# A two-layer gated kernel with routed experts: 64-slot tiles in the second expert layer, and two moves around the first

## The chip, the core and the metric

The kernel runs on one core of a Trainium2 chip. The metric is the device time of one execution in microseconds (us). The profile takes one execution apart by engine: TensorE (PE, with its weight loads as PEld), VectorE (DVE), ScalarE (ACT), GpSimd (POOL), and the DMA queues that the sync engine (SP), ScalarE and GpSimd issue to.

## The reference, cut to what matters

Sixteen batches of 128 tokens, 256 wide (2,048 tokens), pass through two layers. Layer 1 is a long convolution with gating and then a mixture of 32 experts, four for each token, with biases. Layer 2 is cross attention and then a mixture of 32 experts of inner width 96, where each token keeps only as many of its eight best experts as it takes to reach a cumulated weight of 0.8:

```python
cum = jnp.cumsum(renorm, axis=-1)
num_keep = jnp.minimum(jnp.sum((cum < THRESHOLD).astype(jnp.int32), axis=-1) + 1, TOP_K)
...
def body(acc, params):
    w_gu, w_d, ce = params
    gu = x @ w_gu.T
    g, u = jnp.split(gu, 2, axis=-1)
    h = jax.nn.silu(g) * u
    return (acc + h @ w_d.T * ce[:, None], None)
```

The sum over experts is dense in the reference. On the seeded inputs its router keeps 8,192 token-expert pairs in layer 1 and 6,637 in layer 2; the counts for the 32 experts of layer 2 lie between 134 and 292. A kernel needs to compute only these.

## The kernel before, in words

Each expert layer has a `prepare(m)` and an `experts(m)` on each engine (m is 0 for the first layer, 1 for the second). `prepare` normalises the rows, writes them to a table in DRAM, computes the router, the mask and the combine weights `cw`, and builds a table of tiles: each expert gets `n_tiles` tiles of 128 slots (one more than the number of multiples of 128 that its count exceeds), and the table gives each tile its expert and its first slot. `cw` and, in layer 1, the ranks `dest` are written into the table of rows beside the row.

`experts` then runs over pairs of tiles in a software pipeline, two pairs to a loop body. The number of bodies comes from the tile count at run time: (tiles - 32 + 3) // 4 + 8. Eight steps stand unrolled ahead of the loop, and after it come up to six for the drain. For pair v:

- VectorE `mark` (L1404) compares slot numbers with the expert's counts, and TensorE `find_rows` (L971) multiplies the marks with the expert's slice of `find`; VectorE `index` (L1413 to L1423) makes row numbers of it.
- GpSimd `gather` (L574) fetches 128 rows for each of the two tiles by an indirect DMA.
- TensorE `x_turn` (L980) transposes them, ScalarE copies them, TensorE `gate_up` multiplies with the tile's expert (L998; in layer 1 with two bias products, L996), ScalarE and VectorE apply the activation, TensorE `h_turn` (L1006) and `down` (L1013) follow, VectorE `weigh` (L1460, L1464) scales.
- GpSimd `add_rows` sends the two results out: in layer 1 into `y_table` (L587), in layer 2 with an accumulating DMA into `acc[0]` and `acc[1]` (L590), where each waits for the one before it on the same accumulator.

In one TensorE step w stand `find_rows` of pair w-1, `x_turn` of w-3, `gate_up` of w-4, `h_turn` of w-5 and `down` of w-6. GpSimd gathers pair w-1 and sends out pair w-6. At the head of a TensorE step one call (`experts_of`) loads the experts of all its pairs into registers, twelve in the steady state.

Around the first expert loop stand two more pieces of work. At the end of `prepare(0)`, TensorE transposes `cw` (L953, 16 products) and ScalarE copies it to `lgT_b` (L742); TensorE's `experts(0)` waits for these copies (`cwt`), and `bias` after the loop (L1048) uses them. And the sync engine rearranges the residual `X` through DRAM: after the table rows, `cw` and `dest` are issued, 16 DMAs write `x_moved` (L345), and when they have landed one reads it back into `X` (L348). VectorE's `add_rows` after the loop (L1501, L1504) waits for that.

## Time and profile before

| | us |
|---|---|
| three timed runs | 807.27, 811.50, 811.53 (median 811.5) |
| the profiled execution, own time | 810.92 |
| its span, first to last instruction | 809.2 |
| first `find_rows` of layer 1, of layer 2 | 198.91, 556.53 |
| last pair of accumulating DMAs issued from | 785.58 |
| indirect gathers and write-outs, layer 1 | 80 and 80 |
| the same, layer 2 | 68 and 68 |

Over the span PE is busy 68%, DVE 62%, POOL 65%, ACT 28%. A line of a timeline gives the start, the time, the engine, the kernel line, the output and inputs by the program's names, the number of instructions merged, and in brackets how long the engine sat idle before it and what ended that; "issue" is idle time that no semaphore explains. A merged line's time reaches to the modelled end of its last matmul, so the next line can start before it: the distance from start to start is the time that TensorE spent.

### The profile page before, as it was taken

How to read it: one execution, taken by the hardware profiler on the slowest of the kernel's cores; microseconds unless marked ns; L12 is line 12 of the kernel's file. 1: busy time of each engine (PE TensorE's matmuls, PEld its weight loads, DVE VectorE, ACT ScalarE, POOL GpSimd, SP SyncE). 2: the span in 40 equal slices, each digit the busy share in tenths (PEclk: the TensorE clock that was granted, in tenths of full speed). 3: DMA queues.
4: the chain of work that ended last, by engine and by line, in shares of the span. 5: the costliest groups of instructions: out<-in, count | busy, mean ns of one | idle time of the engine just before them, and what ended most of it. 6: DMA issues, size and time to landing. Idle time of an engine off the chain costs nothing.

```text
span 809.2 us, 12676 instructions
## 1 busy us (share of the span) xinstructions
PE 550.8 (68%) x2636; PEld 422.6 (52%) x2637; DVE 505.6 (62%) x1508; ACT 225.1 (28%) x674; POOL 525.9 (65%) x513
## 2 busy tenths in 40 slices
PE   3989995964587788788871576635866766676620
PEld 1444553843476666666650465523755655565520
DVE  5899996494487887877852566286645454444222
ACT  4441110131343433333320445301422222222200
POOL 5789995040477777777765985102688888888770
PEclk9999997567699999999995798557898799889775
DMA  8980021305522322222327934742344444443438
GB/s 282 397 333 0 1 77 79 104 14 101 174 87 89 94 74 84 84 80 85 94 90 266 405 131 144 238 97 48 75 69 67 69 72 75 68 67 61 66 41 311
DMA packets 51056, 96.96 MB, mean 120 GB/s; under 512 B 18500, under 2 KB 39621, under 8 KB 48720
## 3 DMA queue, kind: packets, MB, share of 16 engines
q1 hardware_dynamic: 30256, 62.35, 22.0%
q0 software_dynamic: 20736, 34.23, 19.1%
q8 instruction: 12, 0.20, 0.1%
q14 instruction: 20, 0.16, 0.1%
q10 hardware_dynamic: 32, 0.02, 0.0%
HBM read 72.96 MB, written 33.05 MB: 131 GB/s over the span
## 4 chain that ended last, share of the span: by engine, by line
DVE 23%; PE 21%; issue 20%; POOL 13%; DMA 13%; DVEq 5%; ACT 2%; POOLq 1%; SPq 0%; ACTq 0%
PE bank L867 7%; DMA acc<-X,idx_y 6%; POOL acc L590 5%; POOL X L574 3%; PE bank L998 3%; DVEq L294 3%; DVE scratch L1464 2%; DVE xn L1415 2%; DVE found L1418 2%; POOL wts L619 2%; DMA X<-table,idx_x 2%; PE bank L877 2%; DMA scratch<-table,idx_x 1%; DVE vT L1442 1%; PE bank L1013 1%
## 5 line engine op out<-in xcount | busy, mean ns | idle before, releaser
L590 POOL DMA_INDIRECT acc<-X,idx_y x68 | 108.5, 1595 | 24.8 <-issue 16.5
L574 POOL DMA_INDIRECT scratch<-table,idx_x x80 | 83.7, 1046 | 51.9 <-DVE idx_x L1421 25.2
L971 PE MATMUL bank<-big,toep 128*128 x296 | 56.2, 317 | 66.2 <-issue 38.0
L587 POOL DMA_INDIRECT y_table<-scratch,idx_y x80 | 80.6, 1008 | 28.5 <-issue 15.9
L867 PE MATMUL bank<-scratch,toep 128*128 128x512 f32 x192 | 89.6, 614 | 6.1 <-ACT toep L667 3.6
L574 POOL DMA_INDIRECT X<-table,idx_x x68 | 71.3, 1048 | 33.2 <-issue 18.0
L971 PEld LDWEIGHTS bank<-big,toep 128*128 128x128 f32 x296 | 44.5, 210 | 88.7 <-issue 87.5
L998 PE MATMUL bank<-wts,scratch 128*128 x320 | 82.8, 387 | 0.0
L1013 PE MATMUL bank<-wts,mixed 128*128 (+1 forms) x296 | 82.8, 406 | 0.0
L1404 DVE TENSOR_SCALAR toep<-iota_f,base,starts 16x128 f32<-16x128 f32 x148 | 47.2, 363 | 40.6 <-issue 38.1
L998 PE MATMUL bank<-wts,X 128*128 x272 | 63.5, 389 | 0.0
L1460 DVE SCALAR_TENSOR_TENSOR idx_y<-X 128x2 int32 (+1 forms) x34 | 5.4, 160 | 91.8 <-DMA acc<-X,idx_y 77.9
L867 PEld LDWEIGHTS bank<-scratch,toep 128*128 128x128 f32 x192 | 35.2, 195 | 49.8 <-issue 34.2
L998 PEld LDWEIGHTS bank<-wts,scratch 128*128 128x128 f32 x320 | 56.8, 196 | 5.8
L1013 PEld LDWEIGHTS bank<-wts,mixed 128*128 128x128 f32 (+1 forms) x296 | 54.9, 206 | 5.6 <-issue 0.4
L998 PEld LDWEIGHTS bank<-wts,X 128*128 128x128 f32 x272 | 56.4, 237 | 0.2
L980 PE MATMUL bank<-ident,X 128*128 128x128 f32 x136 | 26.7, 329 | 39.6 <-DMA X<-table,idx_x 39.4
L772 ACT ACTIVATE vT<-fold 128x256 f32<-128x256 f32 x40 | 16.7, 416 | 107.7 <-DVE fold L1432 107.7
L760 ACT ACTIVATE X<-X (+1 forms) x68 | 11.6, 206 | 113.6 <-DMA X<-table,idx_x 113.0
L1230 DVE TENSOR_TENSOR prod<-bank,cols 128x512 f32<-128x512 f32 x64 | 40.9, 679 | 2.4 <-PE bank L867 2.4
L980 PEld LDWEIGHTS bank<-ident,X 128*128 128x128 f32 x136 | 17.5, 163 | 46.4 <-DMA X<-table,idx_x 46.4
L980 PE MATMUL bank<-ident,scratch 128*128 128x128 f32 x160 | 26.3, 289 | 15.8 <-DMA scratch<-table,idx_x 15.8
(250 smaller groups left out, 1238.8 us busy)
## 6 DMA issues: line engine op xcount, KB each, us to landing
wts<-in_experts SPq DMA_DIRECT2D x4, 3072.0 KB, 20.2
wts<-in_experts SPq DMA_DIRECT2D x4, 2560.0 KB, 9.4
wts<-y_table SPq DMA_DIRECT2D x8, 1024.0 KB, 12.2
table<-big SPq DMA_DIRECT2D x8, 512.0 KB, 3.6
cols<-in_ctx_cols SPq DMA_DIRECT2D x4, 512.0 KB, 7.5
big<-in_ctx_rows SPq DMA_DIRECT2D x4, 512.0 KB, 8.1
wts<-rev SPq DMA_DIRECT2D x4, 512.0 KB, 10.0
acc<-no_row SPq DMA_DIRECT2D x1, 2048.0 KB
```

The lines of the kernel that those rows point to most:

```text
L294: _, values = nc.values_load_multi_w_load_instructions(tab_i[0:1, ds(2 * v, 2 * pairs)], engines=(engine,), min_val=0, max_val=NE - 1, ski ...
L574: g.indirect_dma_start(out=xt[:, p, t, :], out_offset=None, in_=table[m], in_offset=bass.IndirectOffsetOnAxis(ap=idx_x[:, p, t:t + 1], axi ...
L587: g.indirect_dma_start(out=y_table, out_offset=to, in_=y[:, p, t, :], in_offset=None, bounds_check=end, oob_is_err=False).then_inc(s[f"sc{ ...
L590: g.indirect_dma_start(out=acc[t], out_offset=to, in_=y[:, p, t, :], in_offset=None, bounds_check=end, oob_is_err=False, compute_op=ALU.add)\
L772: a.activation(sig[:, p, :, :], gmin[:, p, :, :], ACT.Sigmoid, scale=ALPHA).then_inc(s["sig"], 1)
L867: mm = t_.matmul(bank[n][:, :], toep[:, p, (lh - k) * P:(lh - k + 1) * P], kv[:, p, k, half * 512:(half + 1) * 512], start=(k == 0), stop= ...
L971: mm = t_.matmul(bank[1][:, t * WT:(t + 1) * WT], marks[:, p, t, :], big[:, ds(e[t] * WT, WT)], start=True, stop=True)
L980: mm = t_.transpose(bank[0][:, (t * KB + k) * P:(t * KB + k + 1) * P], xt[:, p, t, k * P:(k + 1) * P], ident[:, :])
L998: mm = t_.matmul(dst, xT[:, p, (t * KB + k) * P:(t * KB + k + 1) * P], wts[:, ds(e[t] * width + k * 2 * I, 2 * I)], start=(m == 1 and k == ...
L1013: mm = t_.matmul(bank[6 + p][:, t * D:(t + 1) * D], hT[0:I, p, t, :], wts[0:I, ds(e[t] * width + 4 * I, D)], start=True, stop=True)
L1230: v.tensor_tensor(prod[:, lh, half * 512:(half + 1) * 512].rearrange("p (n j) -> p n j", j=G), bank[n][:, :].rearrange("p (n j) -> p n j", ...
L1404: last = v.tensor_scalar(marks[0:NT, p, t, :], iota_f[0:NT, :], base[0:NT, ds(2 * v_ + t, 1)], starts[:, ds(e[t], 1)], ALU.add, ALU.is_ge)
```

## The change

Three things. In layer 2 the table of tiles counts units of 64 slots (`UNIT`), and a tile of 128 slots holds two units, each with its own expert: `marks_2`, `xT_2` and `hT_2` hold, for each unit, a full 128-column weight block in which the columns of the other unit are zero, and `find_rows`, `gate_up` and `down` run once for each unit and accumulate. TensorE loads four experts ahead of each of these three instead of twelve at the head of the step. The number of bodies in layer 2 becomes (units - 32 + 7) // 8 + 4. The zeros are set by a memset of all of `scratch` on GpSimd. In both layers the table's columns come from two products instead of one. Second, the transposes of `cw` and their copies stand behind `experts(0)`. Third, the sync engine issues `x_moved` and its return right behind the table's rows, ahead of `cw` and `dest`.

```diff
+    UNIT = (P, P // 2)
+    UMAX = (2 * P, 3 * P)
...
-        frow = sb("frow", [NT, P + D])
-        base = sb("base", [P, SMAX])
+        base = sb("base", [P, UMAX[1]])
+        frow = base[0:NT, :]
+        marks_2 = scratch[:, 0:8 * P].rearrange("p (s t u n) -> p s t u n", s=2, t=2, u=2)
+        xT_2 = scratch[:, 8 * P:24 * P].rearrange("p (s c u n) -> p s c u n", s=2, c=2 * KB, u=2)
+        hT_2 = scratch[:, 24 * P:32 * P].rearrange("p (s t u n) -> p s t u n", s=2, t=2, u=2)
...
+        def bodies_of(eng, m):
+            more = eng.value_load(cnt_i[0:1, 0:1], min_val=0, max_val=TOK * TOPK[m] // UNIT[m])
+            units = BODY * P // UNIT[m]
+            return (more + (units - 1)) // units + NE // units
...
@@ sync: experts(m), behind the stores of the table's rows
+                if m == 0:
+                    moved = x_moved.rearrange("(t i b) d -> b i t d", t=NT, i=G)
+                    for b in range(NB):
+                        sp.dma_start(moved[b], X[b * G:(b + 1) * G, :].rearrange("p (t d) -> p t d", t=NT))\
+                            .then_inc(s_moved, 16)
+                    sp.wait_ge(s_moved, 16 * NB)
+                    sp.dma_start(X[:, :], x_moved.rearrange("(p b) d -> p (b d)", b=NB)).then_inc(s_moved, 16)
@@ (the same lines are taken from behind the store of dest)
...
@@ gpsimd: experts(m)
-                g.memset(toep[:, :, :], 0.0).then_inc(s_marks, 1)
+                if m == 0:
+                    g.memset(toep[:, :, :], 0.0).then_inc(s_marks, 1)
                 pool.wait_ge(N[m]["tbw"], 32)
                 if m == 1:
+                    g.memset(scratch[:, :], 0.0).then_inc(s_marks, 1)
                     pool.wait_ge(s["init"], 16 * (NT + 1))
...
@@ scalar: experts(1)
+                    for u in range(2):
+                        of = slice(u * P // 2, (u + 1) * P // 2)
+                        last = a.activation(xT_2[:, p, :, u, of],
+                                            bank[0][:, :].rearrange("p (c n) -> p c n", c=2 * KB)[:, :, of], ACT.Copy)
+                    last.then_inc(s["xt"], 1)
@@ (keep_weights and h_turned are split in the same way)
+                if m == 1:
+                    act.wait_ge(s_marks, 2)
...
@@ tensor: prepare(m); the cw transposes, for m == 0, are taken from behind this product
-                t_.matmul(bank[6][:, :], ones[:, :], spread[:, :, :].rearrange("p n q -> p (n q)"), start=True, stop=True)\
-                    .then_inc(s["tp"], 1)
+                for n in range(2):
+                    mm = t_.matmul(bank[6 + n][:, 0:UMAX[m]], ones[:, :], one_hot_2[:, n * UMAX[m]:(n + 1) * UMAX[m]],
+                                   start=True, stop=True)
+                mm.then_inc(s["tp"], 1)
@@ tensor: experts(m)
-                    pe.wait_ge(N[m]["cwt"], NCH)
@@ tensor: find_rows, m == 1
+                        for n in range(4):
+                            t, u = divmod(n, 2)
+                            mm = t_.matmul(bank[1][:, t * WT:(t + 1) * WT], marks_2[:, p, t, u, :],
+                                           big[:, ds(e[n] * WT, WT)], start=(u == 0), stop=(u == 1))
@@ tensor: gate_up, m == 1
+                        for n in range(4):
+                            t, u = divmod(n, 2)
+                            for k in range(KB):
+                                mm = t_.matmul(bank[2 + p][:, t * 2 * P:t * 2 * P + 2 * I], xT_2[:, p, t * KB + k, u, :],
+                                               wts[:, ds(e[n] * width + k * 2 * I, 2 * I)],
+                                               start=(u == 0 and k == 0), stop=(u == 1 and k == KB - 1))
@@ tensor: down, m == 1
+                        for n in range(4):
+                            t, u = divmod(n, 2)
+                            mm = t_.matmul(bank[6 + p][:, t * D:(t + 1) * D], hT_2[0:I, p, t, u, :],
+                                           wts[0:I, ds(e[n] * width + 4 * I, D)], start=(u == 0), stop=(u == 1))
@@ tensor: step
+                    if m == 0:
+                        e = experts_of(PE, first, pairs - max(over - 1, 0))
+                    def of(lag):
+                        if m == 1:
+                            return experts_of(PE, v - lag, units=4)
@@ tensor: behind experts(0)
+            for t in range(NT):
+                c, n = divmod(t, TPC)
+                mm = t_.matmul(bank[c][0:NE, n * P:(n + 1) * P], cw[:, t * NE:(t + 1) * NE], ident[:, :], start=True, stop=True)
+                if n == TPC - 1:
+                    mm.then_inc(N[0]["cwp"], 1)
+            pe.wait_ge(N[0]["cwt"], NCH)
@@ (scalar: the four copies to lgT_b stand behind experts(0) likewise)
...
@@ vector: prepare(m); the later steps work on C_ = 3 columns of units instead of 2
-                wide = one_hot_2[:, 0:NE * (NT - 1)].rearrange("p (e n) -> p e n", e=NE)
+                W = TOK // UNIT[m] - 1
+                wide = one_hot_2[:, 0:NE * W].rearrange("p (e n) -> p e n", e=NE)
@@ vector: mark
+                    if m == 1:
+                        for n in range(4):
+                            t, u = divmod(n, 2)
+                            last = v.tensor_scalar(marks_2[0:NT, p, t, u, u * P // 2:(u + 1) * P // 2], iota_f[0:NT, 0:P // 2],
+                                                   base[0:NT, ds(4 * v_ + n, 1)], starts[:, ds(e[n], 1)], ALU.add, ALU.is_ge)
```

## Rows read from the trace of the kernel before

**Rows 1.** The page: shares of the chain of work that ended last, by engine.
```profile
DVE 23%; PE 21%; issue 20%; POOL 13%; DMA 13%; DVEq 5%; ACT 2%; POOLq 1%; SPq 0%; ACTq 0%
```

**Rows 2.** Timeline, GpSimd, second loop, the first write-out: start us, us, instruction [idle before].
```profile
579.86 1.63 POOL L590 DMA_INDIRECT acc<-X,idx_y  x1 [0.30 <-PE bank L980]
```

**Rows 3.** Timeline, TensorE matmuls, steps 6 to 8 of the second loop.
```profile
576.39 1.03 PE L1013 MATMUL bank<-wts,mixed 96*128 x4
578.33 0.71 PE L971 MATMUL bank<-big,toep 128*128 x4 [0.91 <-issue]
578.88 0.60 PE L980 MATMUL bank<-ident,X 128*128 128x128 f32 x4
579.32 1.47 PE L998 MATMUL bank<-wts,X 128*128 x8
580.62 0.38 PE L1006 MATMUL bank<-ident,skipv 128*96 128x128 f32 x2
580.84 1.03 PE L1013 MATMUL bank<-wts,mixed 96*128 x4
581.70 0.61 PE L971 MATMUL bank<-big,toep 128*128 x4
...
587.12 0.71 PE L971 MATMUL bank<-big,toep 128*128 x4 [1.98 <-issue]
```

**Rows 4.** Windows, both loops: length; busy PE, PEld, DVE, ACT, POOL; PEclk; DMA.
```profile
262.00:302.00 40.00, 32.18 (x186) 26.58 (x184) 32.33 (x108) 16.02 (x56) 30.84 (x31) 1.00 0.28 87
587.00:640.00 53.00, 35.55 (x180) 30.48 (x180) 25.96 (x92) 12.80 (x40) 43.24 (x33) 0.87 0.41 68
```

**Rows 5.** Timeline, TensorE, start of the second loop.
```profile
556.53 1.23 PE L971 MATMUL bank<-big,toep 128*128 x4 [3.59 <-DVE toep L1404]
...
567.94 2.77 PE L998 MATMUL bank<-wts,X 128*128 x8
570.50 1.07 PE L971 MATMUL bank<-big,toep 128*128 x4
```

**Rows 6.** Timeline, TensorE, start of the first loop.
```profile
198.91 0.71 PE L971 MATMUL bank<-big,toep 128*128 x4 [4.01 <-issue]
...
212.86 1.11 PE L980 MATMUL bank<-ident,scratch 128*128 128x128 f32 x4 [3.35 <-DMA scratch<-table,idx_x]
...
217.15 0.61 PE L971 MATMUL bank<-big,toep 128*128 x4
```

**Rows 7.** Timeline, VectorE, the first mark of each loop.
```profile
193.96 0.59 DVE L1404 TENSOR_SCALAR toep<-iota_f,base,starts 16x128 f32<-16x128 f32 x2 [2.63 <-issue]
...
555.79 0.59 DVE L1404 TENSOR_SCALAR toep<-iota_f,base,starts 16x128 f32<-16x128 f32 x2 [1.47 <-issue]
```

**Rows 8.** Timeline, the sync engine's DMA issues around the first preparation.
```profile
143.50 4.23 SPq L329 DMA_DIRECT2D table<-big  x4
176.82 0.56 SPq L338 DMA_DIRECT2D table<-fold  x1
...
181.33 21.93 SPq L345 DMA_DIRECT2D x_moved<-X  x16
207.36 0.36 SPq L348 DMA_DIRECT2D X<-x_moved  x1
```

**Rows 9.** Timeline: TensorE's transposes of `cw`; VectorE's first add of looked-up rows.
```profile
189.77 5.13 PE L953 MATMUL bank<-ident,fold 128*32 128x128 f32 x32
...
441.00 0.69 DVE L1504 TENSOR_TENSOR X<-X,wts 128x512 f32<-128x512 f32 x1 [13.05 <-POOL wts L619]
```

**Rows 10.** Timeline, second preparation: a step test on VectorE, a memset on GpSimd.
```profile
542.84 0.66 DVE L1347 TENSOR_TENSOR fold<-n_e,steps_f 128x480 f32<-128x480 f32 x1
...
550.14 1.16 POOL L605 MEMSET X<- 128x1280 f32 x1 [7.29 <-DMA table<-fold]
```

**Rows 11.** Timeline, GpSimd, end of the second loop.
```profile
762.83 1.63 POOL L590 DMA_INDIRECT acc<-X,idx_y  x1 [0.30 <-issue]
...
785.58 1.55 POOL L590 DMA_INDIRECT acc<-X,idx_y  x1 [1.15 <-DMA acc<-X,idx_y]
```

More of the change, by code:

```diff
@@ L796, in _ @@
             experts(0)
+            for c in range(NCH):
+                act.wait_ge(N[0]["cwp"], c + 1)
+                a.activation(lgT_b[:, :, c * TPC:(c + 1) * TPC, :],
+                             bank[c][0:NE, :].rearrange("e (t b i) -> e b t i", t=TPC, b=NB), ACT.Copy)\
+                    .then_inc(N[0]["cwt"], 1)
             def normalise(s, ready, into, free):
@@ L1366, in prepare @@
[L1366 to L1373 removed]
+                C_ = UMAX[m] // P
@@ L1389, in prepare @@
                 dve.wait_ge(s["tp"], 1)
-                v.tensor_copy(tab_i[:, :], bank[6][0:1, 0:SMAX])
-                v.tensor_copy(base[:, :], bank[6][:, SMAX:2 * SMAX])
-                link(v.tensor_scalar(place[:, :], bank[6][:, SMAX:2 * SMAX], tile_f[:, 0:1], None, ALU.add))
+                v.tensor_copy(tab_i[:, 0:UMAX[m]], bank[6][0:1, 0:UMAX[m]])
+                v.tensor_copy(base[:, 0:UMAX[m]], bank[7][:, 0:UMAX[m]])
+                if m == 0:
+                    link(v.tensor_scalar(place[:, :], bank[7][:, 0:UMAX[m]], tile_f[:, 0:1], None, ALU.add))
+                else:
+                    for u in range(2):
+                        of = slice(u * P // 2, (u + 1) * P // 2)
+                        last = v.tensor_scalar(place[of, 0:UMAX[m] // 2], bank[7][of, u:UMAX[m]:2], tile_f[of, 0:1],
+                                               float(-u * P // 2), ALU.add, ALU.add)
+                    link(last)
                 dve.wait_ge(s["pd"], 2)
```

141 lines of the change are left out of this document (71 added, 70 removed).

## The prediction

> **What bounds the kernel now.** I read the page first: the chain of work that ended last is spread over VectorE, TensorE, "issue", GpSimd and DMA [rows 1], so no engine bounds the whole, and each stage has to be read by itself. Then the timeline, engine by engine, of the stages that the change touches.
>
> The second expert loop hangs on GpSimd. Its first write-out starts at 579.86 [rows 2] and the one 28 pairs later at 762.83 [rows 11], 6.53 us for each pair. That is two gathers and two accumulating DMAs with 0.3 of idle "issue" before each; nothing else shows up in GpSimd's queue. In the same stretch GpSimd is busy 43.24 of 53 us and TensorE 35.55, part of it at a granted clock that averages 0.87 [rows 4]. Behind the last pair's gather the loop drains: the last five pairs take (785.58 - 762.83) / 5 = 4.55 us each, write-out behind write-out [rows 11].
>
> TensorE's own need can be read where it runs without a gap, in step 7 [rows 3], from start to start: `find_rows` 0.55, `x_turn` 0.44, `gate_up` 1.30, `h_turn` 0.22, `down` 0.86, in all 3.37. At the start of a loop body 587.12 - 581.70 - 3.27 = 2.15 us are added (idle 1.98, "issue") [rows 3]. So before, a body of two pairs asks 8.9 us of TensorE and 13.07 of GpSimd.
>
> The start of the first loop is slow for its kind. VectorE is idle 2.63 us of "issue" ahead of its first mark, where the second loop's is idle 1.47 [rows 7]; `find_rows` of pair 0 runs at 198.91, that is 7.6 us after the tables are ready at 193.96 - 2.63 = 191.33, and in the second loop 2.2 us after (556.53 against 555.79 - 1.47 = 554.32) [rows 5 to 7]. From find 0 to find 4 it takes 18.24 us [rows 6], the second loop 13.97 [rows 5]; inside it stands a wait of 3.35 us for a gather at 212.86 [rows 6]. Two things lie over this stretch: the `cw` transposes, 5.13 us from 189.77 [rows 9], with a last copy of 512 columns behind them (some 0.7 by VectorE's 0.66 for 480 [rows 10], so done at about 195.6), and the 16 residual DMAs, issued from 181.33 for 21.93 us, with the 2 MB return from 207.36 [rows 8].
>
> **The change, part by part.** *Pairs.* By the reference's routing on its own inputs, layer 2 needs 67 tiles of 128, which is 17 bodies or 34 pairs, as the 68 gathers show; in units of 64 it needs 120, which is (88 + 7) // 8 + 4 = 15 bodies, 30 pairs. Layer 1 keeps its 40. At GpSimd's price four pairs are worth 4 x 6.53 = 26.1 us.
>
> *TensorE in the second loop.* `find_rows`, `gate_up` and `down` double: each unit has its own full 128-column weight block and the same moving columns, so each product costs what it cost. Step: 2 x 0.55 + 0.44 + 2 x 1.30 + 0.22 + 2 x 0.86 = 6.08, and half of the 2.15 at the body's start: 7.16 us a pair. That is more than GpSimd's 6.53, so the bound moves to TensorE. Bounds: below it can't go under GpSimd's 6.53. Above: the twelve loads at a step's head now stand as three groups of four in the middle of the step. In step 7 twelve loads cost nothing visible, in step 6 there is 578.33 - 576.39 - 0.86 = 1.08 of "issue" [rows 3]; if such a gap came with every step on top, the pair would take 8.2. I take nothing for them, as in step 7, for four loads should hide where twelve did. The clock: I take the full one. The first loop kept it over 40 us with TensorE busy 32.18 of 40 [rows 4], and the new step is denser (12.2 of 14.3).
>
> What the array's clock would do otherwise: at the 0.87 of the second loop [rows 4] the step would be 6.08 / 0.87 + 1.08 = 8.1. The Trainium skill (TensorE: Matmul & The Clock Gate, HAM oscillation) says that a loop whose TensorE waits for DMA between bursts drops to the lower clock again and again; by it the drops of the second loop belong to its waits for gathers, and go as these waits go. The first loop at 1.00 agrees. By the rule the step is 7.16, by the old mean 8.1.
>
> *The second loop's fill.* In `prepare(1)` the step test on VectorE took 0.66 for 480 columns [rows 10]; 992 columns in it and in its sum add 1.1, the smaller widenings (about 700 columns of copies, tests and spread, at the same 1.4 ns, and a product of 768 columns in place of 512) some 1.4, and four marks in place of two 0.6 [rows 7]: 3.1. The memset of 4,096 columns, at 1.16 for 1,280 [rows 10], takes 3.7 on GpSimd from 550.14 on, done at 553.9, ahead of the first mark; I take 0 for it, and 3.7 as the bound if it held VectorE up. Then finds 0 to 3 run at the lower clock (1.23 each [rows 5]) and double: 4 x 1.2 = 4.8; the first `gate_up` took 2.56 at that clock [rows 5] and adds 1.3 to 2.6, I take 1.3, since denser work should bring the clock up inside it. Two more finds and `gate_up`s and one `down`, at the full clock [rows 3], add 1.1 + 2.6 + 0.86 = 4.6. In all the first `down` ends 13.8 later. Before it ended at 576.39 + 1.03 = 577.42 [rows 3] and its scaling, 512 columns or about 0.7, at 578.1, while GpSimd wrote out at 579.86 [rows 2]; this slack of 1.7 is used up. First write-out: 579.86 + 12.1 = 592.0; bounds 10 and 17 later.
>
> *The second loop's end.* 24 pairs at 7.16 are 171.8. The drain has 5 steps: two of 0.44 + 2.60 + 0.22 + 1.72 = 5.0 on TensorE, three at the old 4.6: 23.7. Last write-out pair: 592.0 + 171.8 + 23.7 = 787.5 against 785.58 [rows 11]: **+1.9 us**. So 26 us of pairs are paid for with 28: 12.1 in the fill, 15.1 in the steps (24 x 0.63), 1 in the drain. The other engines stay inside 7.16: VectorE was busy 25.96 of 53 and ScalarE 12.80 [rows 4], about 3.2 and 1.6 a pair, to which come two marks and four loads, and three small copies.
>
> *The transposes.* Ahead of the first loop, TensorE's wait for `cwt` falls away; what waits next is the first mark. Behind the loop, 16 products and the last copy take 5.1 + 0.7 = 5.8 us [rows 9, 10], then `bias`, two products of 256 columns, 0.9 to 1.7 by `down` [rows 3] at one clock or the other. VectorE adds `bias`'s sum first and the looked-up rows next, at 441.00 after 13.05 idle [rows 9]; the loop's last scaling ended before those 13 us, at 428 or earlier, so `bias`'s sum is there by about 435.5. Some 5 us of cover, cost 0. Without cover it would be 5.8.
>
> *The residual rows.* The table stores end at 143.50 + 4.23 = 147.73; 16 issues take 21.93 to 169.7; landed 4.1 later (203.26 to 207.36 before), at 173.8; the return is issued there. The sync engine then waits for `cw`, which it sent at 176.82 [rows 8], 3 us later: nothing is delayed in its queue. Behind it stand `dest` and, for GpSimd, the memset and the first gather. The 2 MB in flight can hold `cw` and `dest` up, but find 0 isn't through before 194, 12 us behind the issue of `dest` at 181: 0.
>
> *The first loop's head.* With both gone, I give it the second loop's pace: find 0 at 191.33 + 2.21 = 193.54, 5.4 earlier; to find 4 13.97 and 1.3 for the two bias products of 256 columns that only layer 1 has (at most 1.7, by `down`'s 0.43 for one [rows 3], doubled for the lower clock), 15.3 in place of 18.24: 2.9. **-8.3 us**, and the loop behind keeps its length. Bounds: at least 4.2, if find 0 needs behind the tables the 3.3 us that it took behind the copies (194.7); at most 5.4 + 4.3 = 9.7.
>
> *Sum.* -8.3 + 1.9 = -6.4. The profiled execution took 810.92 (span 809.2), which becomes 804.5; it stands 0.6 under the median of 811.5. I say 804.5, 0.9% under the median.
>
> **The rivals.**
>
> *GpSimd stays the bound.* Part of the 2.15 at a body's start is its twelve loads; with four, the step may shrink to 6.6. For it: step 7 has no gap. Against: 6.08 leaves only 0.9 a body for everything. 24 x 0.57 = 13.7 less: 791.
>
> *TensorE's sequencing is exposed (slower).* Place: the groups of four loads ahead of `gate_up` and `down`, and a clock that drops. Each 0.1 us a step costs 2.4; slower by over 0.5% begins at 7.16 + (815.6 - 804.5) / 24 = 7.62. At 7.75 it is 819. For it: the 1.08 in step 6, the mean clock of 0.87. Against: step 7 and the first loop.
>
> *The moves do less than they seem to.* The slow "issue" is not of the DMAs: only 4.2 us come, 804.5 + 4.1 = 809. For it: find 0 waited for copies in any case. Against: the second loop, 1.2 and 4.3 us quicker in the same code.
>
> The Trainium skill (Advanced Engine Details and Errata, Engine Queue Depths) gives TensorE a queue of 64 instructions, which would hide small groups of loads inside a step; the gap of 1.08 in step 6 shows that it doesn't always. By it the second rival has only its clock left.
>
> **How the numbers follow.** Chances: forecast 0.42 (its own range 799 to 811), GpSimd bound 0.19, sequencing exposed 0.20, small gain at the head 0.14, the rest 0.05. The range 789 to 818 holds the forecast, the quicker rival and most of the slower one. A measurement of this kernel can tell 0.5%, about 4 us, from no change. Faster by more than that (under 807.4): 0.33 + 0.19 + 0.06 = 0.58; within it: 0.08 + 0.08 + 0.05 = 0.21; slower: 0.15 + 0.01 + 0.05 = 0.21.
>
> **What would show it.** 60 gathers in layer 2; write-outs there 7.2 us apart, with GpSimd idle on VectorE's results, and TensorE at full clock; find 0 of layer 1 at 193 to 194 and find 4 by 209; the first accumulating write-out 9 us later behind find 0 of layer 2 than before; the residual issues from 147.7 to 170 with `cw` right at 177; VectorE's first residual add unmoved against the loop's end. The prediction is wrong if write-outs come every 6.6 or 7.7 us, or if find 0 of layer 1 moves by less than 4.

## The result: 784.4 us, 3.2% faster

The changed kernel takes 784.42 us (median of 4, 782.50 to 785.73) against 811.51 before (807.27 to 811.70); the ratio is 0.9685, 95% interval 0.9658 to 0.9711. That is 27 us less, where 7 were forecast and the range ended at 789. The profiled execution took 784.06 us (span 782.3), so the spans differ by 26.9.

The second loop first. GpSimd in the changed kernel, the first write-out, the one 24 pairs later, and the last pair's first (start us, us, instruction, [idle before]), for [rows 2, 11]:

```profile
576.04 1.63 POOL L598 DMA_INDIRECT acc<-X,idx_y  x1 [1.71 <-DVE X L1533]
...
732.78 1.62 POOL L598 DMA_INDIRECT acc<-X,idx_y  x1 [0.30 <-issue]
...
756.34 1.56 POOL L598 DMA_INDIRECT acc<-X,idx_y  x1 [0.77 <-DMA acc<-X,idx_y]
```

(732.78 - 576.04) / 24 = 6.53 us a pair, to the hundredth what it was, and "issue" of 0.30 ahead of it: the bound is still GpSimd's queue of DMAs. TensorE in the same loop, two step starts and what lies between, the second of them the start of a body's second step, which is where [rows 3] had the gap:

```profile
580.03 1.06 PE L991 MATMUL bank<-big,scratch 128*128 x8
580.93 0.60 PE L1005 MATMUL bank<-ident,X 128*128 128x128 f32 x4
581.37 2.77 PE L1021 MATMUL bank<-wts,scratch 128*128 x16
583.97 0.38 PE L1038 MATMUL bank<-ident,skipv 128*96 128x128 f32 x2
584.19 1.89 PE L1047 MATMUL bank<-wts,scratch 96*128 x8
585.92 1.06 PE L991 MATMUL bank<-big,scratch 128*128 x8
```

A step is 585.92 - 580.03 = 5.89 us, and no idle time stands in brackets at 585.92, where [rows 3] had 1.98. The windows of both loops (length; busy PE, PEld, DVE, ACT, POOL; PEclk; DMA share; GB/s), for [rows 4]:

```profile
245.00:285.00 40.00, 32.35 (x186) 27.13 (x187) 32.39 (x108) 16.04 (x56) 30.26 (x30) 1.00 0.28 85
580.00:633.00 53.00, 52.15 (x331) 48.77 (x331) 31.91 (x116) 18.04 (x74) 43.23 (x33) 1.00 0.47 80
```

TensorE is busy 52.15 of 53 us in the second loop and at the full clock (2.4 GHz), where it was 35.55 at 0.87. That looks like a TensorE bound; it isn't one. The first steps of the loop, 5.89 us each, run ahead of GpSimd's pairs; later ones wait for them, as these two starts of `find_rows` show, 6.55 us apart:

```profile
681.05 1.06 PE L991 MATMUL bank<-big,scratch 128*128 x8
...
687.60 1.06 PE L991 MATMUL bank<-big,scratch 128*128 x8
```

The start of the second loop, TensorE, for [rows 5], and of the first, for [rows 6]:

```profile
190.69 1.23 PE L996 MATMUL bank<-big,toep 128*128 x4 [3.97 <-DVE toep L1473]
...
204.73 0.61 PE L996 MATMUL bank<-big,toep 128*128 x4
...
546.87 2.10 PE L991 MATMUL bank<-big,scratch 128*128 x8 [4.44 <-DVE scratch L1468]
550.59 2.10 PE L991 MATMUL bank<-big,scratch 128*128 x8 [1.62 <-DVE X L1492]
...
560.80 3.48 PE L1021 MATMUL bank<-wts,scratch 128*128 x16
564.12 1.06 PE L991 MATMUL bank<-big,scratch 128*128 x8
```

VectorE's marks and the step test, for [rows 7, 10], and the sum of looked-up rows, for [rows 9]:

```profile
189.95 0.59 DVE L1473 TENSOR_SCALAR toep<-iota_f,base,starts 16x128 f32<-16x128 f32 x2 [1.74 <-issue]
...
428.33 0.69 DVE L1575 TENSOR_TENSOR X<-X,wts 128x512 f32<-128x512 f32 x1 [8.62 <-POOL wts L629]
...
530.17 1.19 DVE L1398 TENSOR_TENSOR fold<-n_e,steps_f 128x992 f32<-128x992 f32 x1
...
545.75 1.86 DVE L1468 TENSOR_SCALAR scratch<-iota_f,base,starts 16x64 f32<-16x64 f32 x8 [1.30 <-issue]
```

And the sync engine's issues, for [rows 8]:

```profile
140.39 4.23 SPq L337 DMA_DIRECT2D table<-big  x4
144.66 22.38 SPq L343 DMA_DIRECT2D x_moved<-X  x16
170.54 0.36 SPq L346 DMA_DIRECT2D X<-x_moved  x1
173.69 0.56 SPq L353 DMA_DIRECT2D table<-fold  x1
177.65 1.46 SPq L357 DMA_DIRECT2D table<-scratch  x1
```

From one landmark to the next the 26.9 us come out like this; "forecast" is the prediction's term, in the sixth entry 24 pairs at 7.16 less the old 182.97:

| stretch | before | after | change | forecast |
|---|---|---|---|---|
| start to first table store | 143.50 | 140.39 | -3.1 | 0 |
| to find 4 of loop 1 | 73.65 | 64.34 | -9.3 | -8.3 |
| to the sum of looked-up rows | 223.85 | 223.60 | -0.2 | 0 |
| to find 0 of loop 2 | 115.53 | 118.54 | +3.0 | +3.1 |
| to its first write-out (fill) | 23.33 | 29.17 | +5.8 | +9.0 |
| 28 or 24 pairs | 182.97 | 156.74 | -26.2 | -11.2 |
| last five pairs | 22.75 | 23.56 | +0.8 | +1.0 |
| to the end of the span | 23.62 | 25.96 | +2.3 | 0 |

The fifth and sixth entries carry 18 of the 20.5 us by which the sum missed. The first is scatter between executions (below). Of the last no experiment was made; it lies between 24.5 and 26.0 us in the nine profiles with units of 64, and between 23.4 and 24.5 in the ten without.

### The profile page after: what moved, and what is told of

Same layout as the page of the kernel before. It is cut to its first block, busy times and chain, and to the rows that moved or that the text cites. A ratio compares the mean times of both kernels' runs of the same rounds, so it can differ in the third digit from the quotient of the medians.

```text
span 782.3 us, 13801 instructions
## 1 busy us (share of the span) xinstructions
PE 595.2 (76%) x3032; PEld 470.6 (60%) x3033; DVE 507.6 (65%) x1525; ACT 235.7 (30%) x774; POOL 506.9 (65%) x497
## 4 chain that ended last, share of the span: by engine, by line
DVE 26%; PE 21%; issue 19%; POOL 13%; DMA 12%; DVEq 5%; ACT 3%; SPq 1%; POOLq 0%; ACTq 0%
DMA acc<-X,idx_y 5%; PE bank L1021 4%; DVEq L302 3%; DVE scratch L1533 2%; POOL acc L598 2%; POOL fold L514 2%; POOL X L582 2%; PE bank L1047 2%; DVE xn L1484 2%; POOL X L507 2%; DVE found L1487 2%; PE bank L991 2%; DMA X<-table,idx_x 2%; PE bank L1005 1%; DVE vT L1511 1%
## 5 line engine op out<-in xcount | busy, mean ns | idle before, releaser
L1021 PE MATMUL bank<-wts,scratch 128*128 x480 | 85.6, 332 | 2.2 <-issue 1.6
L1021 PEld LDWEIGHTS bank<-wts,scratch 128*128 128x128 f32 x480 | 78.1, 192 | 6.9 <-issue 6.8
L1030 PE MATMUL bank<-wts,scratch 128*128 x320 | 82.0, 385 | 0.0
L1030 PEld LDWEIGHTS bank<-wts,scratch 128*128 128x128 f32 x320 | 56.2, 194 | 5.6
L1047 PE MATMUL bank<-wts,scratch 96*128 x240 | 58.4, 388 | 0.2 <-issue 0.2
L996 PE MATMUL bank<-big,toep 128*128 x160 | 30.4, 317 | 34.5 <-DVE scratch L1492 19.9
L996 PEld LDWEIGHTS bank<-big,toep 128*128 128x128 f32 x160 | 23.0, 205 | 48.3 <-issue 48.2
L1533 DVE TENSOR_SCALAR X<-bank,X 128x256 f32<-128x256 f32 x60 | 26.3, 479 | 38.2 <-PE bank L1047 38.2
L1047 PEld LDWEIGHTS bank<-wts,scratch 96*128 96x128 f32 x240 | 44.5, 195 | 5.7 <-issue 0.4
L1052 PE MATMUL bank<-wts,mixed 128*128 x160 | 42.5, 391 | 0.0
L991 PE MATMUL bank<-big,scratch 128*128 x240 | 35.9, 297 | 8.5 <-DVE scratch L1468 4.4
L991 PEld LDWEIGHTS bank<-big,scratch 128*128 128x128 f32 x240 | 34.5, 209 | 11.6 <-issue 10.3
```

What stands on the lines that cost most here:

```text
L991: mm = t_.matmul(bank[1][:, t * WT:(t + 1) * WT], marks_2[:, p, t, u, :], big[:, ds(e[n] * WT, WT)], start=(u == 0), stop=(u == 1))
L996: mm = t_.matmul(bank[1][:, t * WT:(t + 1) * WT], marks[:, p, t, :], big[:, ds(e[t] * WT, WT)], start=True, stop=True)
L1021: mm = t_.matmul(bank[2 + p][:, t * 2 * P:t * 2 * P + 2 * I], xT_2[:, p, t * KB + k, u, :], wts[:, ds(e[n] * width + k * 2 * I, 2 * I)], s ...
L1030: mm = t_.matmul(dst, xT[:, p, (t * KB + k) * P:(t * KB + k + 1) * P], wts[:, ds(e[t] * width + k * 2 * I, 2 * I)], start=False, stop=(k = ...
L1047: mm = t_.matmul(bank[6 + p][:, t * D:(t + 1) * D], hT_2[0:I, p, t, u, :], wts[0:I, ds(e[n] * width + 4 * I, D)], start=(u == 0), stop=(u ...
L1052: mm = t_.matmul(bank[6 + p][:, t * D:(t + 1) * D], hT[0:I, p, t, :], wts[0:I, ds(e[t] * width + 4 * I, D)], start=True, stop=True)
```

## The experiments

All were timed beside the kernel before on the same chip; its medians there were 810.1 to 811.0 us. "Waits" rows below are of TensorE in 585 to 735 us: matmul line, what it waited for, us in all, times, longest. For the kernel before that view says

```profile
PE bank L980 <- DMA X<-table,idx_x: 28.3, 20, 3.4
PE bank L971 <- issue: 21.1, 12, 2.0
```

L971 is `find_rows`: one gap of some 2 us in each of the 12 bodies. It stands ahead of the body's second step: eight steps are unrolled, so in [rows 3] step 8, at 581.70, is the first of the loop, and step 9, at 587.12, is the second. The prediction, and some expectations below, call this place the body's start; "What makes the gap" shows what is there.

### Units and moves, each alone

`units_only` is the changed kernel with both moves undone.

> The changed kernel with both moves undone: layer 2 in units of 64 slots, but the combine weights are transposed ahead of the first expert loop and the residual rows are issued behind `dest`, as before the change. By the comparison of the two profiles the units give -15 us (fill +5.8, 24 intervals instead of 28 at 6.53 us -26.2, prepare(1) and marks +2.9, drain and tail about +2.8) and the moves -9 us, with some 3 us of the convolution stage not accounted for. Theory A (the convolution's 3 us is chance or an execution's own): median 811.5 - 15 = 796 us, that is 0.981 of before. Theory B (the 3 us come with the rows that now share memory with another tensor): about 793 us, and the first table store starts at 140.4 instead of 143.5. Rival (the moves are worth nothing and the units everything): 784 us.

`moves_only` is the kernel before with both moves.

> The kernel before with both moves and nothing else. Theory A: find 0 of layer 1 about 5 us earlier and find 4 about 9 us earlier against the first table store; nothing of it is lost later, so 811.5 - 9 = 802.5 us, 0.989 of before, and the first table store still at 143.5. Theory B: the same if the convolution's 3 us belong to the units' edit; if they belong to the moves, 799.5 and a first table store at 140.4. Rival (the earlier start of loop 1 is lost again at its end, since GpSimd or the accumulating DMAs set the pace): 811.5.

Measured: units 793.35 us, ratio 0.9774 (0.9736 to 0.9813); moves 799.37, 0.9857 (0.9821 to 0.9893). By the medians that is -17 and -11, together -28, where both at once gave -27 and, taken again, -25.5: the two changes add up within the scatter. The rivals (units everything; moves lost again) fall. The first table store started at 141.20 and 142.01. Over all profiles taken here it starts between 140.39 and 143.52 (nine, median 141.3) with `frow` in shared memory and between 140.73 and 143.50 (ten, median 142.2) without: the 3.1 us are scatter between executions; up to 1 us for the shared memory isn't ruled out. Each expectation was some 3 us too slow, 2.3 and 1.5 us of it the table store, which started earlier in these profiles than the 143.50 that they took.

### The moves, each alone

```diff
 # residual_only, in the kernel before: behind the table's stores
+                if m == 0:
+                    moved = x_moved.rearrange("(t i b) d -> b i t d", t=NT, i=G)
+                    for b in range(NB):
+                        sp.dma_start(moved[b], ...)
...
```

> The kernel before with the residual rows alone moved up behind the table's stores; the combine weights are transposed ahead of the first loop as before. Theory (two causes lie over the head of loop 1: the transposes before find 0, the residual transfers over the first gathers): find 0 comes behind the transposes' copies, as in the kernel before (about 56 us behind the first table store), but the wait of 3 to 5 us for a gather ahead of the second `x_turn` falls to 1 us or less: 4 to 5 us gained, 806 us. Rival (the two moves only work together, because what comes first was always one of them): 810 us.

`cw_only` moves the transposes of `cw` and their copies behind `experts(0)` and leaves the residual rows.

> The kernel before with the transposes of the combine weights alone moved behind the first loop; the residual rows are still issued behind `dest`. Theory: find 0 about 5 us earlier against the first table store (50 to 51 us behind it), but the gathers of the first pairs are still held up by the 2 MB under way, since the residual issues end at the same moment as before; the wait for a gather ahead of the second `x_turn` grows, so find 4 comes at most 1 to 5 us earlier: 806 to 810 us. Rival (the whole gain at the head is the transposes'): 800 us.

Measured: residual rows 803.76 us, 0.9917 (0.9891 to 0.9943); transposes 809.21, 0.9979 (0.9942 to 1.0016), not told from no change. TensorE at the head of loop 1, first `residual_only`, then `cw_only`:

```profile
197.31 0.71 PE L972 MATMUL bank<-big,toep 128*128 x4 [2.46 <-issue]
...
206.99 1.11 PE L981 MATMUL bank<-ident,scratch 128*128 128x128 f32 x4 [0.29 <-DMA scratch<-table,idx_x]
...
210.89 0.61 PE L972 MATMUL bank<-big,toep 128*128 x4
```

```profile
193.68 1.23 PE L960 MATMUL bank<-big,toep 128*128 x4 [5.75 <-DVE toep L1400]
...
209.98 0.61 PE L960 MATMUL bank<-big,toep 128*128 x4
215.21 0.76 PE L969 MATMUL bank<-ident,scratch 128*128 128x128 f32 x4 [4.62 <-DMA scratch<-table,idx_x]
```

Counted from the first table store (143.27 and 141.60), find 4 comes after 67.6 and 68.4 us, 6.0 and 5.3 sooner than before (73.65). That one figure of before is itself a draw: over the eight profiles with the old head it lies between 70.2 and 76.3, over the nine with both moves between 63.6 and 64.8. With the transposes alone TensorE then waits 4.62 us for a gather at 215.21, behind the residual issues (179.42 to 201.50) and the start of the 2 MB return (205.68), and GpSimd's second group of sums of looked-up rows behind the loop starts 298.3 us after the table store, as in the kernel before (298.2; 295.0 to 299.8 over the eight). With the residual rows alone it is 292.1, with both 288.2 (287.5 to 290.2 over the nine). So by the profiles the moves aren't a sum: the transposes' 4 us count only once the transfers are out of the way. Each of the two rests on one profile, and the times (-7, -1 and, together, -11, each with an interval of 2 to 3 either way) fit this but don't prove it.

### The gap in each body: loads in groups

`split_loads_before`, the kernel before; then `head_twelve_after`, the changed one:

```diff
-                    e = experts_of(PE, first, pairs - max(over - 1, 0))
+                    if m == 0:
+                        e = experts_of(PE, first, pairs - max(over - 1, 0))
                     def of(lag):
+                        if m == 1:
+                            return experts_of(PE, v - lag)
```

```diff
+                    else:
+                        e = {lag: experts_of(PE, v - lag, units=4) for lag in (1, 4, 6) if due(v, over, lag)}
                     def of(lag):
                         if m == 1:
-                            return experts_of(PE, v - lag, units=4)
+                            return e[lag]
```

> The kernel before, with TensorE's loads of the second loop's expert numbers in three groups of two inside each step where they are used (as the changed kernel places them, but in units of 128) in place of twelve at the head of each body. Theory (the 2.15 us at a body's start are those loads): the idle time of about 2 us ahead of the body's first products of the second loop shrinks to 0.5 us or less; write-outs stay 6.53 us apart, because GpSimd is the bound, and the time stays 811.5 within 0.5%. Rival (the 2 us are the loop's branch, or TensorE waiting with slack for a gather that GpSimd delivers every 6.53 us): the idle time stays about 2 us; time 811.5 too. Third (small groups of loads are exposed one by one): the step's sum grows, seen as idle time of 0.3 to 1 us ahead of `gate_up` and `down`; time 811.5 up to 818.

> The changed kernel with the second loop's twelve expert numbers of a step loaded together at the step's head on TensorE, in place of three groups of four where they are used; the same loads in number. Theory (loads in one block at a loop body's head cost TensorE about 2.15 us, as the profile of before was read): TensorE's pair is 5.88 + 1.08 = 6.96 us, more than GpSimd's 6.53; write-outs 6.96 apart, 24 x 0.43 = 10 us, so 794 us. If both steps of a body pay, 5.88 + 2.15 = 8.0: 784.4 + 24 x 1.5 = 820. Rival (the 2.15 us of before were slack, in which TensorE waited for what GpSimd delivers, or are hidden in the queue ahead of TensorE): write-outs stay 6.53 apart, 784.4 us within 0.5%.

Measured: 811.03 us (1.0003, 0.9978 to 1.0028) and 785.66 (0.9693, 0.9651 to 0.9734). Waits of the first, then the second:

```profile
PE bank L980 <- DMA X<-table,idx_x: 32.5, 21, 2.4
PE bank L998 <- issue: 6.3, 19, 0.5
PE bank L971 <- issue: 3.5, 10, 0.5
```

```profile
PE bank L1005 <- DMA X<-table,idx_x: 8.7, 18, 1.3
```

In the kernel before, the groups take the gap from 21.1 us to 3.5 and bring up 6.3 ahead of `gate_up`. In the changed kernel, the same twelve values at the head cost nothing, so my theory for `head_twelve_after` (794 to 820) fell: moving the loads about inside the step is not why the gap is gone there. What this run does not test is the load of the kernel before, which took 3.15 us in one piece; its own are three loads of four values, some 0.33 us each.

### The gap and the length of the step

`long_gate_before` issues the products of `gate_up` twice; `long_step_before` those of `find_rows` and `down` too:

```diff
-                        for k in range(KB):
+                        for k in (2 * tuple(range(KB)) if m == 1 else range(KB)):
```

> The kernel before, with the products of the second loop's `gate_up` issued twice (16 instead of 8 a step, the output unchanged), the twelve loads still at each body's head. Theory (the loads at the head hold TensorE's sequencer up, and what shows as idle time of 2.15 us is what is left of it behind the work that TensorE still has queued): 1.30 us more of work a step leaves 2.15 - 1.30 = 0.85 us of the gap ahead of the body's first `find_rows`. Rival (the gap is a fixed price of the loop's branch or of the loads, paid behind whatever work): it stays at 2.0 us. In either case GpSimd goes on to set the pace (4.67 + 1.0 us a pair of TensorE against 6.53): write-outs 6.53 us apart, the time 811 us within 0.5%.

> The kernel before, with the products of `find_rows`, `gate_up` and `down` of the second loop all issued twice: a TensorE step as long as that of the changed kernel (about 5.9 us), in the old scheme of twelve loads at each body's head; the output unchanged. Theory (cover by queued work): no idle time of over 0.3 us ahead of the body's first `find_rows`, pairs 6.53 us apart as GpSimd sets them, and a longer fill and drain as in the changed kernel, +6 to +8 us: 818 us. Rival (the gap is a fixed price): 5.9 + 1.08 = 6.96 us a pair on TensorE, more than GpSimd's 6.53, 28 x 0.43 = 12 us on top: 830 us.

Measured: 812.81 us (1.0019, 0.9988 to 1.0050) and 817.20 (1.0088, 1.0046 to 1.0129). Waits, in this order:

```profile
PE bank L980 <- DMA X<-table,idx_x: 25.2, 22, 1.8
PE bank L971 <- issue: 6.1, 11, 0.7
```

```profile
PE bank L980 <- DMA X<-table,idx_x: 2.9, 7, 0.5
PE bank L971 <- issue: 2.1, 8, 0.4
```

Steps of 3.4, 4.7 and 5.9 us leave gaps of 1.8, 0.6 and 0.2 us a body (21.1 / 12, 6.1 / 11, 2.1 / 12), with the same load ahead of them. The first 1.3 us of work take nearly as much off the gap; the second dose finds little left to cover. The rival, 6.96 us a pair and 830, fell: write-outs stay 6.54 us apart.

### What makes the gap

```profile
L294 PEldq TENSOR_LOAD <-tab_i x1: 3152/3152/3152, 583.6 to 583.6; - x1
L294 PEldq TENSOR_LOAD <-tab_i x1: 849/849/849, 589.3 to 589.3; - x1
L277 PEldq COMPARE_BRANCH  x12: 220/220/232, 588.9 to 733.0; - x12
```

Both loads bring twelve values. Through the loop the load of a body's first step takes 0.85 us and that of its second 2.9 to 3.2, and each gap ends some 0.4 us behind the end of the long one; the gap of 0.91 at 578.33 in [rows 3] stands behind a long one too, 2.88 us from 575.2. What differs between the two is the place in `tab_i` where they start: a multiple of four in the first step (4q - 12), two beyond one in the second (4q - 10). The unrolled steps 1 to 7 fit this: 2, 4, 6, 8, 10 and 12 values from place 0 take 0.55, 0.34, 0.83, 0.60, 1.08 and 0.85 us, and twelve from place 2 take 2.88. By these rows each four from a multiple of four adds some 0.25 us (0.34, 0.60, 0.85), and each other value about as much alone (2.88 / 12 = 0.24). With units of 64 a pair has four values, so in the changed kernel every load starts at a multiple of four. No run shifted the table alone, so this cause is read from the rows and not tested.

`head_loads_after` loads all 24 numbers of the pairs in flight at the step's head of the changed kernel; `double_loads_before` loads the twelve twice.

> The changed kernel with the old scheme of loads: all expert numbers of the six pairs in flight, 24 of them, loaded at the head of each step on TensorE instead of the twelve that are used. Theory (the sequencer is held up by each load, and its time shows when it goes beyond the work that TensorE has queued): twice as many loads take 4.3 us or more at a body's start against some 5 us of queued work, so gaps of 0 to 2 us appear at a body's start; a body has 13.07 - 11.76 = 1.3 us to spare, so the time goes up by at most 12 x 0.7 = 8 us: 784 to 793. Rival (the number of loads is of no matter): 784.4 us, no idle time.

> The kernel before, with the second loop's twelve expert numbers of a step loaded twice over on TensorE at the step's head (the second set is used; the output unchanged). Theory (the loads hold TensorE's sequencer up, and the 2.0 us of idle time ahead of a body's first `find_rows` are what is left of that behind the queued work): all of the second twelve is exposed, so the gap of 2.0 grows by their whole price, to 3 to 5 us, and gaps of 1 us or more come up at the middle of the body; TensorE's 8.9 us a body become 11 to 13, at or under GpSimd's 13.07: 811 us within 0.5%, at most 820. Rival (the loop's branch and not the loads makes the gap, and the groups of the other experiment only moved it by chance): the gap stays at 2.0 us, 811.

Measured: 783.91 us (0.9658, 0.9623 to 0.9692), with no "issue" on TensorE at all; and 810.29 (0.9995, 0.9963 to 1.0028), which tells nothing, for its trace has 84 loads of `tab_i` on TensorE, as many as the kernel before. The 24 values of `head_loads_after`, which start at a multiple of four, take less than the old long one (the least below is of the drain, which loads fewer):

```profile
L302 PEldq TENSOR_LOAD <-tab_i x24: 1262/1774/1949, 585.9 to 733.1; - x24
```

Hence `two_loads_before`, where both sets are used, and `head_six_before`, with three loads of two numbers at the head:

```diff
+                    e2 = experts_of(PE, first, pairs - max(over - 1, 0)) if m == 1 else e
...
-                        return e[at:at + 2]
+                        return (e if lag == 1 else e2)[at:at + 2]
```

> The kernel before, with the twelve expert numbers of a step of the second loop loaded twice at the step's head on TensorE, and both sets used: the first by `find_rows`, the second by `gate_up` and `down` (in the experiment before this one the unused first set was left out of the compiled program, so it ran as the kernel before). Theory (the loads make the gap): the idle time ahead of a body's first `find_rows` grows from 2.0 us to 2.5 to 4, and one of 0.3 us or more appears ahead of the second step's; TensorE still has room in 13.07 us a body, so 811 us within 0.5%. Rival (the loop's branch makes the gap): it stays at 2.0 us.

> The kernel before, with only the six expert numbers that a step uses, in three loads of two, all at the step's head on TensorE. In the experiment that put these three loads where they are used the gap at the body's start fell from 1.9 us to 0.4. Theory N (the number of values loaded in one block makes the gap): 6 in place of 12 leave 1 us or less at the body's start. Rival P (the place makes it: what stands at the head can't run beside the products of this step): the gap stays at 1.9 to 2.2 us. The time is 811 us within 0.5% by both, as GpSimd sets the pace.

Measured: 820.32 us (1.0134, 1.0089 to 1.0178) and 810.00 (0.9993, 0.9965 to 1.0021). Waits:

```profile
PE bank L971 <- issue: 56.9, 11, 5.3
```

```profile
PE bank L980 <- DMA X<-table,idx_x: 35.3, 21, 2.3
PE bank L971 <- issue: 9.0, 11, 1.2
```

A second block of twelve adds 5.2 - 2.0 = 3.2 us to the gap, which is what its own load takes (3.0 to 3.2); the body is then 13.5 to 13.9 us long, more than GpSimd's 13.07, and write-outs are 6.90 us apart. In the body's other step the two loads take 0.85 to 1.2 us each, and no gap shows. Three loads of two values, 0.53 to 0.85 us each, take some 2 us with what lies between them, in place of 3.2, and leave 0.8 a body (9.0 / 11). So the time that the loads take makes the gap, and not the number of values: 24 took 1.6 to 1.95 us, twelve 0.85 or some 3.2. The branch doesn't: it took 0.22 us, and behind it comes the step without a gap. The Trainium skill (Advanced Engine Details and Errata, Control Flow Timing) puts a compare-and-branch at about 108 ns; the row here has twice that, and both are far from 2 us.

### TensorE's room beside GpSimd

`double_turn_after` and `double_find_after` issue `h_turn`'s and `find_rows`' products twice.

> The changed kernel with the two transposes of `h_turn` issued twice in the second loop (the output unchanged): TensorE's pair 5.88 + 0.21 = 6.09 us, still less than GpSimd's 6.53. Theory (0.65 us of slack in TensorE): write-outs 6.53 us apart, 784.4 us within 0.5%, the same as without. Rival (TensorE is the bound): 24 x 0.21 = 5 us more, 789.5.

> The changed kernel with `find_rows` of the second loop issued twice on TensorE (16 products a step instead of 8; the output is unchanged). Theory (TensorE needs 5.88 us a pair and GpSimd 6.53, so TensorE has 0.65 us to spare): 5.88 + 0.90 = 6.78 us a pair, so the bound passes to TensorE with 24 x 0.25 = 6 us, and the four finds of the fill at twice the price add 4 x 0.9 to 4 x 1.2 us, some 4: 784.4 + 10 = 794 us. Rival (TensorE was already the bound by its sequencer, the 0.2 us gaps ahead of `gate_up` being the sign): each pair costs the full 0.9, 24 x 0.9 = 22 us and the fill 4: 810 us.

Measured: 785.91 us (0.9692, 0.9638 to 0.9746) and 794.93 (0.9796, 0.9765 to 0.9826). In the first, write-outs stay 6.53 us apart. In the second, they run from 580.76 to 743.57, 6.78 us a pair, as 5.88 + 0.90 says; GpSimd idles 0.5 ahead of two of them:

```profile
641.92 1.63 POOL L598 DMA_INDIRECT acc<-X,idx_y  x1 [0.52 <-issue]
...
648.72 1.63 POOL L598 DMA_INDIRECT acc<-X,idx_y  x1 [0.55 <-issue]
```

With 6.09 nothing is lost, with 6.78 the bound has passed. TensorE had 0.65 us of room.

### The fill's clock, and products that nobody reads

`warm_fill_after`, then `warm_early_after`, which moves the first group ahead of the load of expert numbers:

```diff
+            def warm(n):
+                for _ in range(n):
+                    t_.matmul(bank[2][:, 0:P], ident[:, :], ident[:, :], start=True, stop=True)
...
                 mm.then_inc(s["tp"], 1)
+                if m == 1:
+                    warm(11)
...
+                    if m == 1 and isinstance(v, int) and 0 < v < 4:
+                        warm(4)
                     pe.wait_ge(s["mark"], v + 1)
```

> The changed kernel with products on `ident` that nobody reads, into a bank that is free at that time, in the idle stretches of TensorE ahead of the first four `find_rows` of layer 2 (16 ahead of the first, 6 ahead of each other; the output unchanged). In the changed kernel's profile these four finds run at the lower clock, 2.10 us for eight products, and the clock is up only inside the first `gate_up`. Theory (what keeps the clock down there is that TensorE is idle between the finds): the clock comes up one to three finds earlier, each then takes about 1.06, and the first write-out comes 2 to 4 us earlier: 781 to 783 us, if nothing of it is lost. Rival (what is between the finds is VectorE's and the gathers' time, and the fill hangs on these): 784.4. Opposite (the extra products, at the lower clock 0.26 us each, hold the finds up): 786 to 788.

> The changed kernel with products on `ident` that nobody reads: 11 right behind the last products of layer 2's `prepare`, where TensorE then idles for 4.4 us, and 4 ahead of each of the second to fourth `find_rows`; in the experiment before this one the first group stood behind TensorE's load of the expert numbers, came 3 us late and held find 0 up by some 5 us, while finds 1 to 3 came every 2.8 us instead of 3.7. Theory (the finds' clock is worth 3 x 0.9 us of the fill once find 0 isn't held up): first write-out 2.5 to 4 us earlier against find 0's mark than in the changed kernel, 781 to 782 us. Rival (the clock doesn't come up in time, since the extra products are too few): finds every 3.7 us as before, 784.4.

> The changed kernel, as it is, beside the other two on the same chip: 784.4 us, 0.968 of the kernel before. It is what the 2.5 to 4 us of the experiment with the early products are measured against, and a second profile of the convolution stage: by theory A the first table store starts anywhere between 140.4 and 143.5 us; by theory B it starts at 140.4 again.

Measured: 788.25 us (0.9721, 0.9676 to 0.9766); 782.63 (0.9664, 0.9627 to 0.9702); and the changed kernel again 785.47 (0.9695, 0.9662 to 0.9727). TensorE of `warm_early_after`:

```profile
542.39 3.60 PE L940 MATMUL bank<-ident 128*128 128x128 f32 x22
547.04 1.16 PE L999 MATMUL bank<-big,scratch 128*128 x8 [1.05 <-DVE scratch L1476]
...
549.82 1.16 PE L999 MATMUL bank<-big,scratch 128*128 x8 [0.73 <-DVE X L1500]
```

The windows over these finds (entries as above, the granted clock behind the busy times), the changed kernel and then `warm_early_after`, and last the latter's window at the loop's end:

```profile
546.00:558.00 12.00, 7.14 (x28) 6.16 (x28) 7.26 (x31) 1.48 (x6) 4.18 (x4) 0.50 0.16 44
546.00:558.00 12.00, 8.22 (x65) 7.40 (x65) 9.38 (x38) 1.91 (x9) 5.37 (x6) 1.00 0.19 53
731.00:738.00 7.00, 6.11 (x27) 5.75 (x28) 0.45 (x3) 2.13 (x9) 4.68 (x3) 0.76 0.45 48
```

The first three finds take 1.16 us instead of 2.10, the first three starts come 2.8 us apart instead of 3.7, and the granted clock is 1.00 (2.4 GHz) where it was 0.50 (1.2 GHz). From the first mark (545.92) to the first write-out (572.59) it is 26.67 us, in the changed kernel 30.29 (545.75 to 576.04) and 30.38 when taken again: 3.6 us of the fill were the lower clock. Little of it reached the end. From the first mark to the last pair's write-out (755.50) it is 209.58 us against 210.59 and 210.64, 1.0 us less: the last five pairs take 26.16 us in place of 23.5, behind a wait of 1.89 us for a gather at 731.89 and a `gate_up` of 4.31 us where the clock had fallen to 0.76. The times, 2.8 us apart from `after_again` with intervals that overlap, agree in sign and prove nothing alone. In `warm_fill_after` 16 products stood behind the load of expert numbers, began 3.2 us after TensorE fell idle, and held find 0 up by what the others gained: 30.57 us to the first write-out. TensorE had been idle between bursts ahead of the slow finds, and was kept busy ahead of the quick ones; the Trainium skill (TensorE: Matmul & The Clock Gate, HAM oscillation) tells of loops whose waits between bursts bring the clock down, and the 0.50 and 1.00 above agree with that.

## Why the prediction was wrong

**The step that failed** is "half of the 2.15 at the body's start: 7.16 us a pair. That is more than GpSimd's 6.53, so the bound moves to TensorE." The gap stood in [rows 3], but it was read as a fixed price of the loop. It is what one load of registers in a body's second step, 3.15 us long, leaves once the products already queued have run. In the changed kernel neither half of that is there: its loads take 0.33 us each, and its step is 5.9 us long. The long step alone would have done: with the old loads, steps of 5.9 us left 0.2 us a body (`long_step_before`). Shorter loads do part of it alone: some 2 us of them in steps of 3.4 us left 0.8 (`head_six_before`); loads as short as the changed kernel's were not run in the old step. Without the gap TensorE needs 5.88 and GpSimd's 6.53 stays the bound: 24 x (7.16 - 6.53) = 15.1 us of the 20.5. A slip in the sum weighs little beside this: the step of [rows 3] is 3.37 and not 3.27, so the gap adds 2.05 and the pair would have come to 7.11. From the trace before the change two things warned: twelve values cost 1.98 in one place of [rows 3] and nothing in another, and the loads' own rows say 3152 ns for one and 849 for the other. The rival "GpSimd stays the bound" (791 us) was right in its mechanism, and its reason, smaller loads, was half of it; the other half, longer steps over the queue, it did not have.

**TensorE's step.** 6.08 forecast, 5.88 measured: `find_rows` takes 0.90 for eight products, not twice 0.55, and no loads in the middle are seen beyond 0.2.

**The clock** was full, as forecast. The second rival (groups of loads exposed, clock down) had its first half right in the old kernel (6.3 us over 12 bodies), and hardly in the new (1.6 us ahead of `gate_up` in 585 to 735 us); the clock stayed up.

**The fill**: +9.0 forecast, +5.8 measured. Of 4.8 + 1.3 up to find 4 came 3.3: three finds cost 0.87 each and not 1.2, the fourth stands where TensorE waited 0.70 and 0.60 for gathers before and costs nothing, `gate_up` 0.7 to 0.8, as the clock rose beside it (0.50 in 558 to 562 us, 0.97 in 562 to 566). From find 4 to the write-out it was 11.92 - 9.36 = 2.6, forecast 4.6 - 1.7 = 2.9.

**prepare(1)**: 3.1 forecast, 3.0 measured; the 4,096 columns of memset took 3.51 us on GpSimd, ahead of the first mark and free.

**The first loop's head**: -8.3 forecast, -9.3 measured, inside its bounds; by the medians over all profiles (74.8 and 64.3 us from the first table store to find 4) it is -10.4, a little over the upper one of 9.7. It was priced as two separate gains; the profiles show the transposes' gain hanging on the residual rows' move. `cw` was sent 3.2 us behind the return, undelayed, as forecast.

**The transposes behind the loop**: 3.68 us on TensorE, then `bias`'s sum on VectorE at 419.03, and 8.62 us of idle before the looked-up rows at 428.33. The cover held; the cost was 0.

**The drain**: 23.7 forecast, 23.6 measured. The last stretch, +2.3, was put at nothing.

## What to carry over

Idle time of "issue" can be what an instruction of the sequencer leaves behind queued work. Before carrying it into another loop, look up that instruction's own row, here a load of registers, and whether the same one is short elsewhere; then subtract what the step grows by. When an engine's sum comes close to the bound of another, price both branches; here 0.6 us a pair decided 15 us. When two things lie over the same stretch, ask what each gains with the other still there.

## What the runs showed of the hardware

- A load of twelve values from `tab_i` into TensorE's registers took 0.85 us where it started at a multiple of four values and 2.9 to 3.2 where it started two beyond one; four values took 0.33, two 0.53 to 0.85, and 24 from a multiple of four 1.6 to 1.95. That the place makes the difference is read from these rows, not tested alone.
- Such a load showed as idle time only beyond the work already queued: 3.1 us of it left 1.8, 0.6 and 0.2 us with steps of 3.4, 4.7 and 5.9 us; a second one of the same length added all its 3.2 us.
- Eleven unread products in TensorE's idle time ahead of the first of four short bursts, and four ahead of each of the others, brought the granted clock from 0.50 to 1.00 and the bursts from 2.10 to 1.16 us for eight products. The first result came 3.6 us sooner, the last 1.0; sixteen behind a load gained nothing.
- With 16 DMAs issued over 22 us and their 2 MB return still under way at the loop's head, a wait of 4.62 us for a gather stood there, and the sums behind the loop came no sooner though the loop had started sooner (`cw_only`); with the same transfers issued 33 us earlier the wait at this place was 0.27 (`moves_only`). One profile each.
